# Moving the second pair's router weights by one head, a bank for the router's first layer, and a new order of exponentials and weight pieces

### Which function is being tuned?

```python
x = x + xattn(layernorm(x), ctx_1024, ...)
x = x + attn(layernorm(x), wq, wk, wv, wo)      # 16 heads of 64, causal
x = x + ffn(layernorm(x), ...)

def ffn(x, ...):
    h = relu(layernorm(x @ rW1.T + rb1) * ln_g + ln_b)
    probs = softmax(h @ rW2.T + rb2)             # 8 experts
    tp, ti = top_k(probs, 2)
    gates = one_hot(ti) weighted by tp / tp.sum()
    for each expert e:                           # 16 heads of 16
        q, k, v = x @ qW[e].T + qb[e], x @ kW[e].T + kb[e], x @ vW[e].T + vb[e]
        out += gates[e] * (softmax(q k^T / 4) v @ oW[e].T + ob[e])
    return out
```

### What does the change do?

The router's weights and gates of the second pair are transposed in the loop's second head (h = 1) and not its first, and those of the first pair ahead of the loop; VectorE works out the first pair's shares right after its choice. The router's first layer goes into bank 0 and no longer waits for `x_hi`. In the second stage, exponentials, maxima and output copies of the last tiles are reordered. The weight pieces are split in a new order, and three of them earlier, in place of after all the keys. The second and third key units move into the first head, one value unit moves behind the first key unit, and the value units of the later groups start one head on.

```diff
@@ -40,7 +40,7 @@
             8: (3, QUERY), 10: (3, OUT)}
-SPLIT = [(0, VALUE), (0, KEY), (1, VALUE), (0, QUERY), (2, VALUE), (1, KEY), (0, OUT)] + list(SPLIT_AT.values())
+SPLIT = [(0, VALUE), (0, QUERY), (1, VALUE), (0, KEY), (1, KEY), (0, OUT), (2, VALUE)] + list(SPLIT_AT.values())
...
@@ -277,7 +277,7 @@
         def key_bank(h):
-            return bank[1] if h == 1 else bank[5]
+            return bank[1] if h == 2 else bank[5]
...
@@ -602,16 +602,19 @@
             def router_hidden(pair):
-                pe.wait_ge(x_hi_made, pair + 1)
+                pe.wait_ge(xT_copied, 5 + pair)
                 pe.wait_ge(ld["router"], 96)
+                if pair == 0:
+                    pe.wait_ge(s2_masked, 2 * NT)
                 for t in (2 * pair, 2 * pair + 1):
                     for c in range(C):
-                        last = mm(bank[6 + pair][:, (t % 2) * P:(t % 2 + 1) * P], xnT[:, c, t * P:(t + 1) * P],
+                        last = mm(bank[0][:, t * P:(t + 1) * P], xnT[:, c, t * P:(t + 1) * P],
                                   rw1[:, c, :], start=(c == 0), stop=(c == C - 1))
...
                 pe.wait_ge(h_ready, pair + 1)
+                pe.wait_ge(x_hi_made, pair + 1)
                 for t in (2 * pair, 2 * pair + 1):
...
@@ -659,11 +662,11 @@
                     pe.wait_ge(x_lo_made, 2)
-                if h < KEYS_AHEAD:
-                    pe.wait_ge(v3_copied, min(EARLY_VALUES - 1 + h, EARLY_VALUES))
-                    wait(pe, k3_copied, h - 1)
+                if h <= KEYS_AHEAD:
+                    pe.wait_ge(v3_copied, EARLY_VALUES - (h == 0))
+                    wait(pe, k3_copied, (0, 1, 0, 2)[h])
                 else:
-                    pe.wait_ge(v3_copied, min(EARLY_VALUES + h - KEYS_AHEAD + 1, NT * GROUPS))
+                    pe.wait_ge(v3_copied, min(EARLY_VALUES + h - KEYS_AHEAD, NT * GROUPS))
                     wait(pe, k3_copied, h)
...
@@ -689,7 +692,7 @@
                 else:
-                    pe.wait_ge(k3_copied, n - EARLY_VALUES + KEYS_AHEAD)
+                    pe.wait_ge(k3_copied, n - EARLY_VALUES + KEYS_AHEAD + 1)
                 parts = [(a, b, c) for a, b in ((x_hi, w_hi), (x_hi, w_lo), (x_lo, w_hi)) for c in range(C)]
...
@@ -715,7 +718,7 @@
                 if h == 0:
-                    pe.wait_ge(k3_copied, 2)
+                    pe.wait_ge(k3_copied, 3)
                 for t in range(NT):
...
@@ -830,9 +833,9 @@
             project(23)
+            project(22)
+            transposes2(2)
             y2(1)
-            transposes2(2)
-            project(22)
             heads2(2, 0)
...
@@ -853,30 +856,32 @@
             values3(0, 2)
+            weight_transposes(0)
+            gate_transposes(0)
             values3(0, 3)
             router_transposes(1)
+            router_logits(1)
             values3(1, 2)
-            router_logits(1)
-            values3(1, 3)
             queries3(0)
...
             keys3(0)
-            keys3(1)
-            keys3(2)
+            values3(1, 3)
...
                     scores3(h)
-                if h < EARLY_VALUES:
-                    values3(h // HEADS + 2, h % HEADS)
                 if h == 0:
-                    for pair in range(2):
-                        weight_transposes(pair)
-                        gate_transposes(pair)
+                    keys3(1)
+                    keys3(2)
+                if 1 <= h <= EARLY_VALUES:
+                    values3((h - 1) // HEADS + 2, (h - 1) % HEADS)
                 if 1 <= h <= H:
...
                     queries3(h + 1)
+                if h == 1:
+                    weight_transposes(1)
+                    gate_transposes(1)
                 if h == 3:
...
@@ -1094,17 +1099,18 @@
             high_parts(0, VALUE)
+            high_parts(0, QUERY)
             copy_o2(0, 1)
...
             copy_o2(1, 0)
+            copy_o2(1, 1)
+            exp2(3)
+            copy_projected(22)
+            copy_pT2(2)
+            high_parts(1, VALUE)
             high_parts(0, KEY)
-            exp2(3)
-            copy_o2(1, 1)
-            high_parts(1, VALUE)
-            copy_pT2(2)
-            copy_projected(22)
             copy_o2(2, 0)
...
@@ -1112,30 +1118,30 @@
             copy_o2(3, 0)
+            high_parts(1, KEY)
             copy_o2(3, 1)
             copy_v3(0, 0)
-            high_parts(0, QUERY)
+            high_parts(0, OUT)
             router_relu(0)
...
             copy_x_hi(1)
+            router_exp(0)
             copy_v3(1, 1)
...
             copy_v3(0, 2)
+            copy_weight(0)
+            copy_gates(0)
             copy_v3(0, 3)
...
             copy_v3(1, 2)
-            high_parts(2, VALUE)
-            copy_v3(1, 3)
             copy_here(1)
             copy_k3(0)
+            high_parts(2, VALUE)
+            router_exp(1)
+            copy_v3(1, 3)
             copy_k3(1)
-            copy_k3(2)
-            router_exp(0)
-            router_exp(1)
-            high_parts(1, KEY)
-            high_parts(0, OUT)
...
@@ -1146,12 +1152,13 @@
                     copy_pT3(h - 1)
-                if h < EARLY_VALUES:
-                    copy_v3(h // HEADS + 2, h % HEADS)
                 if h == 0:
-                    for pair in range(2):
-                        copy_weight(pair)
-                        copy_gates(pair)
+                    copy_k3(2)
+                if h == 1:
+                    copy_weight(1)
+                    copy_gates(1)
+                if 1 <= h <= EARLY_VALUES:
+                    copy_v3((h - 1) // HEADS + 2, (h - 1) % HEADS)
                 if h + KEYS_AHEAD < H:
...
@@ -1243,20 +1250,20 @@
             low_parts(0, VALUE)
+            low_parts(0, QUERY)
             scale2(2)
+            scale2(3)
+            low_parts(1, VALUE)
+            root(STAGE_NORM[2][0])
             low_parts(0, KEY)
-            scale2(3)
-            root(STAGE_NORM[2][0])
-            low_parts(1, VALUE)
             x_low_part(0)
+            low_parts(1, KEY)
             root(ROUTER_NORM[0])
-            low_parts(0, QUERY)
+            low_parts(0, OUT)
             root(STAGE_NORM[2][1])
...
             low_parts(2, VALUE)
-            low_parts(1, KEY)
-            low_parts(0, OUT)
...
@@ -1398,16 +1405,22 @@
-            def softmax2(t):
+            def max2(t):
                 for half in range(2):
...
                     ve.tensor_reduce(mx[:, t % 2, hs], by_parity(E[:, t % 2], half), AX.X, ALU.max).then_inc(s2_max, 1)
+
+            def less_max2(t):
                 for half in range(2):
...
                     ve.tensor_tensor(part, part, bc(mx[:, t % 2, hs], L), ALU.subtract).then_inc(s2_sub, 1)
+
+            def softmax2(t):
+                max2(t)
+                less_max2(t)
...
@@ -1440,7 +1453,7 @@
                 dve.wait_ge(h_made, pair + 1)
-                link(ve.tensor_tensor(hid[:, tiles_of(pair), :], bank[6 + pair][:, 0:D].rearrange("p (t j) -> p t j", t=2),
+                link(ve.tensor_tensor(hid[:, tiles_of(pair), :], bank[0][:, D * pair:D * pair + D].rearrange("p (t j) -> p t j", t=2),
                                       rb1[:, :].unsqueeze(1).to_broadcast([P, 2, P]), ALU.add))
...
@@ -1486,7 +1499,7 @@
                 weights = shared[:, pair].rearrange("p t s n -> p (t s) n")
-                dve.wait_ge(xT_made, 6)
+                dve.wait_ge(xT_made, 5 + pair)
                 dve.wait_ge(picked_ready, pair + 1)
...
@@ -1592,8 +1605,9 @@
             copy_o2(1, 0)
-            softmax2(3)
+            max2(3)
             copy_o2(1, 1)
+            less_max2(3)
             copy_projected(23)
...
@@ -1606,13 +1620,13 @@
             add_y(1, 1, y2_made)
+            norm_y(1, 1)
             router_choice(0)
-            norm_y(1, 1)
+            router_shares(0)
             router_bias(1)
...
             mask_q3(0)
-            router_shares(0)
             router_shares(1)
...
```

### What did one profiled run look like?

One profiled execution on the slowest core, in us unless ns is written; L12 is line 12 of the kernel. 1 busy time (PEld: TensorE's weight loads), 2 busy tenths in 40 slices (PEclk: granted clock), 3 DMA queues, 4 the chain that ended last, 5 costly groups with the idle time before them and its releaser, 6 DMA issues.

```text
span 310.4 us, 6485 instructions
## 1 busy us (share of the span) xinstructions
PE 274.0 (88%) x2672; PEld 209.6 (68%) x2672; DVE 184.6 (59%) x329; ACT 109.4 (35%) x203; POOL 110.3 (36%) x104
## 2 busy tenths in 40 slices
PE   6868976899999998899986999999999999998683
PEld 2523555687588585687764678788887777776672
DVE  3154996714295786345367676655566666667752
ACT  1301343421224534523445554244343242233210
POOL 3011233301022345514236656366255354223321
PEclk9999999999999999999999799999999999999976
DMA  7949129560000230453031523230002000000001
GB/s 232 418 181 401 56 86 422 105 136 0 2 2 0 65 75 2 91 115 71 0 68 31 125 52 68 70 64 7 0 2 71 0 2 2 0 2 0 2 0 68
DMA packets 35516, 23.99 MB, mean 77 GB/s; under 512 B 29848, under 2 KB 33568, under 8 KB 33952
## 3 DMA queue, kind: packets, MB, share of 16 engines
q1 hardware_dynamic: 35296, 23.06, 25.5%
q0 software_dynamic: 192, 0.52, 0.6%
HBM read 23.06 MB, written 0.52 MB: 76 GB/s over the span
## 4 chain that ended last, share of the span: by engine, by line
PE 66%; DVE 19%; issue 5%; ACT 3%; DMA 3%; POOL 2%; POOLq 0%; SPq 0%; DVEq 0%; ACTq 0%
PE banks L653 12%; PE banks L533 9%; PE banks L748 7%; PE banks L696 6%; PE banks L735 5%; PE banks L709 5%; PE banks L596 3%; PE banks L540 3%; PE banks L451 2%; PE banks L584 2%; DVE E L1516 2%; DVE mx L1510 2%; DMA big<-in_ctxT 2%; ACT PT L893 2%; PE banks L555 1%
## 5 line engine op out<-in xcount | busy, mean ns | idle before, releaser
L1212 POOL TENSOR_TENSOR w_lo<-raw,w_hi 128x512 fp32r<-128x512 f32 x32 | 42.3, 1346 | 19.5 <-ACT w_hi L893 19.5
L1221 POOL TENSOR_TENSOR o_lo<-w,o_hi 128x512 fp32r<-128x512 f32 x16 | 20.4, 1275 | 48.8 <-ACT o_hi L893 48.8
L1176 POOL TENSOR_TENSOR E<-E,recip 128x1024 f32<-128x1024 f32 x8 | 15.2, 1902 | 48.5 <-DVE recip L1419 31.0
L533 PE MATMUL banks<-xnT,w 128*128 128x256 f32 x128 | 29.3, 382 | 0.2 <-ACT xnT L893 0.2
L533 PEld LDWEIGHTS banks<-xnT,w 128*128 128x128 f32 x128 | 23.9, 190 | 3.5 <-issue 0.3
L735 PE MATMUL banks<-PT,V 64*128 64x128 f32 x256 | 18.6, 285 | 8.1 <-ACT PT L893 8.1
L1510 DVE TENSOR_REDUCE mx<-banks 128x8 f32<-128x512 f32 x16 | 11.1, 691 | 24.5 <-PE banks L709 24.5
L1027 ACT ACTIVATE w<-banks,qk_bias 128x512 f32<-128x512 f32 x16 | 11.0, 690 | 40.0 <-PE banks L653 40.0
L735 PEld LDWEIGHTS banks<-PT,V 64*128 64x128 f32 x256 | 15.5, 187 | 14.2 <-ACT PT L893 11.7
L1201 POOL TENSOR_TENSOR E<-E,recip 128x512 f32<-128x512 f32 x16 | 16.7, 1042 | 22.8 <-DVE recip L1524 22.8
L1533 DVE SCALAR_TENSOR_TENSOR w<-banks,v_bias,w 128x1024 f32<-128x1024 f32 x16 | 20.4, 1276 | 6.0 <-PE banks L735 6.0
(11 more groups left out here) (138 smaller groups left out, 549.5 us busy)
## 6 DMA issues: line engine op xcount, KB each, us to landing
big<-in_ctxT SPq DMA_DIRECT2D x8, 1024.0 KB, 8.3
raw<-in_w_qk SPq DMA_DIRECT2D x16, 256.0 KB, 3.9
raw<-in_w_v SPq DMA_DIRECT2D x8, 256.0 KB, 3.9
raw<-in_w_o SPq DMA_DIRECT2D x32, 64.0 KB, 2.4
w<-in_w2q SPq DMA_DIRECT2D x1, 1024.0 KB, 4.9
w<-in_w2k SPq DMA_DIRECT2D x1, 1024.0 KB, 7.0
w<-in_w2v SPq DMA_DIRECT2D x1, 1024.0 KB, 9.0
w<-in_w2o SPq DMA_DIRECT2D x1, 1024.0 KB, 12.3
```

Of the source, the lines that this page charges most:

```text
L533: last = mm(into[:, D * i:D * i + D], w[:, c, j * P:(j + 1) * P], xnT[:, c, 2 * P * pair:2 * P * pair + 2 * P], start=(c == 0), stop=(c == ...
L1212: nc.gpsimd.tensor_tensor(low, whole, high, ALU.subtract).then_inc(w_lo_made, 1)
L1221: nc.gpsimd.tensor_tensor(o_lo[:, h % 2, :], oT[:, h % 2, :], o_hi[:, h % 2, :].bitcast(F32), ALU.subtract)\
```

### How long did it take before?

| what | before |
| --- | --- |
| median of 3 runs | 310.98 us (309.69 to 313.56) |
| the profiled execution | 312.17 us, span 310.4 us |
| granted TensorE clock, mean | 0.981 |
| TensorE matmuls busy | 274.0 us (88%) |
| VectorE / ScalarE / GpSimd busy | 184.6 / 109.4 / 110.3 us |
| chain that ended last | TensorE 66%, VectorE 19%, issue 5%, ScalarE 3% |

### What was predicted before the run?

TensorE was taken to set the pace, standing still where VectorE router steps end later; 2.57 + 1.69 + 1.18 + 0.86 = 6.30 us, against 1.18 us of new waits, gave a 5.12 us gain, to 305.8 us (range 303.0 to 309.5).

### What happened to the run time?

The kernel now needs 0.99% less time.

| what | before | after |
| --- | --- | --- |
| median of 20 runs each | 312.04 us (309.14 to 314.96) | 308.71 us (306.90 to 310.95) |
| after / before | | 0.9901, 95% interval 0.9878 to 0.9925 |
| the profiled execution, its span | 312.17 us, 310.4 us | 310.95 us, 309.1 us |
| its mean granted TensorE clock | 0.981 | 0.967 |
| TensorE matmuls busy | 274.0 us (88%) | 277.6 us (90%) |

The kernel became 1.0% faster, about 3.1 us (312.04 x 0.0099). The ratio leaves out the executions of a slower state and the medians do not, so the ratio of the two medians, 0.9893, is not quite the same number. The profiled execution of after is the slowest of its twenty, so its trace shows the places of the waits well, but less gain than the medians.

The account below looks back on a forecast made before the run.

Parts of the forecast that it names:

- three waits of TensorE that should go: Second pair's weight transposes in the first head 2.57 us, second pair's choice 1.18, second-stage output copy behind an exponential 0.86.
- the second pair's weights being used one head on: In the head loop: these weights get a whole head more to arrive, towards removing the 2.57 us wait.
- the first pair's shares leaving the chain ahead of it: Ahead of the second pair's weight transposes: the shares no longer lengthen that chain, towards removing the 2.57 us wait.
- the new waits: Logits directly after the router's transposes, and first head's output behind just-copied weights: together estimated as a 1.18 us loss.
- the slow matmuls behind the longest wait: Two units of six matmuls after the 2.57 us wait take 2.05 and 2.44 us, not 1.40: 1.69 us gain.
- the second pair's step on VectorE: In the router: it takes 1.72 us, the first pair's 0.69; fewer GpSimd weight pieces would run beside it.

### Why the kernel became 1.0% faster, and not the 1.7% that was forecast

The main cause of the measured outcome is the entry into the head loop: the first pair's shares and weights ahead of it, the second and third key unit behind the first scores, the value units one head on. With the new entry alone on the kernel before, the time is 0.9893 of before; with everything but the new entry it is 1.0016; the whole change is 0.9901.

Within the entry, the place of the two key units is needed: with them back ahead of the loop the kernel takes 0.9973 of before. Behind the first scores they give TensorE 2.8 us of work while VectorE finishes the shares and the first softmax, and there they do not wait for the copy of the last value unit. By the trace of that run the cover is worth 0.71 us and the copy's wait 1.08 us. By the traces the earlier shares are another part: before, the second pair's weights are made 6.35 us after the first scores start (163.78 to 170.13 us); with these weights used in the first head again and all else changed, it is 3.10 us (164.06 to 167.16 us). The later place of the value units is worth 0.98 us by the traces. Neither the shares nor the value units were tried by themselves.

Point by point:

- The forecast named three waits of TensorE that should go, 0.86, 1.18 and 2.57 us. All three are gone in the trace after.
- It credited the loss of the longest one to the second pair's weights being used one head on, and to the first pair's shares leaving the chain ahead of it. The first half failed. With those weights put back into the first head the kernel stays as fast (0.9867, 0.9822 to 0.9912) and TensorE does not wait there; the key units ahead of them and the earlier shares are what covers it.
- It priced the new waits at 1.18 us, for two of them: the logits and the first head's outputs. Those two measure 0.47 and 0.64 us, so they were sized well. The term was far too small all the same, and it is the step of the sum that failed by most, because other new waits were missed: 0.44, 0.57, 0.52, 0.84, 0.84, 0.98 and 0.63 us, 4.82 us in all. The 0.98 us, at the second pair's router transposes, belongs to the new entry: with the entry alone it is 0.99 us, and VectorE makes the first pair's shares just ahead of that step. The 0.63 us is the first head's softmax, which the two key units do not cover in full. By the traces, the others come from the weight pieces that now lie beside a softmax, a norm and the router, and from a norm that starts later. Against that stand five shorter waits of before that also went and were not counted (0.75, 0.77, 0.68, 0.27 and 0.51 us, 2.98 us).
- It counted the slow matmuls behind the longest wait, 1.69 us, in full as gain. In the profiled execution after, nothing of that came: slow matmuls stand behind the new waits, 1.59 us near 131 us (0.54 at the heads, where 1.69 us stands for 1.15, and 1.05 at the output product, 4.77 for 3.72) and 1.65 us near 159 us (2.19 + 2.26 less 2 x 1.40). Other executions have fewer, so how much of the 1.69 us came on average is not shown.
- It expected the second pair's step on VectorE to get away from the weight pieces of GpSimd. Fewer lie there, two low parts in place of six, but the step takes 1.75 us after and 1.72 us before. With the new entry alone, where no low part runs there, the same step takes 0.69 us.
- It did not see that the loop would gain 0.98 us from the value units.

By the two traces, the three named waits (4.61 us) and the five others (2.98 us) are gained, and the new ones (1.11 and 4.82 us) are lost: 1.66 us. With 0.98 us in the loop that is 2.64 us. The profiled execution gives 1.55 us of it back to more slow matmuls (1.59 + 1.65 - 1.69), which leaves 1.1 us. From the projection ahead of the second tile's first heads to the tenth head's scores, where both have done the same work, before takes 137.97 us (106.99 to 244.96) and after 136.80 us (107.51 to 244.31), 1.2 us less. The medians differ by more: the profiled execution after is at a mean granted clock of 0.967, where the twenty runs after have 0.982 in the mean.

The same count, less waiting from the second tile's first heads to the third head's scores and 0.98 us for the loop, is within the interval of every run that has the new place of the value units. For the whole change it gives a ratio of 0.992 (measured 0.9901). With the new entry alone the waits are 6.53 us and the count gives 0.992 (0.9893); with the second pair's weights back in the first head 5.13 us and 0.988 (0.9867); with the two key units back ahead of the loop 8.07 us and 0.997 (0.9973); with the router's root ahead of a weight piece 7.23 us and 0.995 (0.9911); with the second tile's output product earlier 6.75 us and 0.993 (0.9937).

What stays open: with everything but the new entry the waits are 7.13 us, 0.83 us less than before, and the time shows no gain (1.0016, 0.9974 to 1.0057). Two attempts to take the new waits ahead of the loop away singly (the router's root ahead of a weight piece, 0.9911; the second tile's output product earlier, 0.9937) each lengthened a wait there, and neither is told apart from the whole change.

### What carries over to other kernels?

When TensorE waits for a short chain on another engine, look first for work that depends on nothing in that chain and can stand between the chain's start and its use; moving the use itself later may change nothing, and a run with each moved alone tells which it was. Before moving background work of one engine earlier, list what it will then run beside and what will stand behind it in that engine's list. A wait that is removed is worth its length only if what follows it was not waiting for something else as well.

### What did the runs show of the hardware?

The granted clock varied between executions of the same kernel, and the time with it. Over the twenty runs after, two with a mean granted clock of 0.994 took 306.90 and 307.10 us, and the one with 0.967 took 310.95 us. Equal waits do not always lower it: the trace of the kernel with the router's root moved ahead of a weight piece on GpSimd has the same four waits ahead of the third tile's output product (0.57, 0.52, 0.84 and 0.38 us) as the trace after, yet its product takes 3.72 us and not 4.77. The granted clock in 40 slices of each span, after first:

```profile
PEclk9999977999999999979979999999999999999995
```

```profile
PEclk9999999999999999999999999999999999999999
```

The second trace runs at the upper level, 2.4 GHz, nearly throughout and has a span of 304.7 us; in the first, the two single slices with a 7, from 131 and from 155 us on, hold stretches at 1.2 GHz, behind the waits at the norm's transposes and at the router's. The Trainium skill, "TensorE: Matmul & The Clock Gate" (Part 1), says of a kernel's start that how many matmuls run at the lower rate differs from run to run. The twenty runs after, with mean clocks from 0.967 to 0.994, show a like spread, and the first trace above has its slow stretches in the middle of the kernel.

VectorE was slower beside GpSimd than I had allowed for. A multiplication with two operands in SBUF took 0.43 us alone and 1.37 us beside a low part, and one of 128x512 took 0.69 and 1.75 us. The Trainium skill, "SBUF — State Buffer" (Who interferes with whom), states that a VectorE instruction with two SBUF inputs contends with a GpSimd instruction that reads SBUF, and that one with at most one, outside certain modes, does not. The rows of these two operations agree. Two rows go further. The norm's step, which reads one tile and two values per partition, was slow beside a low part as well: 2.63 us for its two instructions, and 0.74 us without one. And in the trace of before, the first pair's step of 128x512 started at 165.29 us and took 0.69 us although a low part started at 165.36 us; each slow step shown here started while a low part was running.
